# Which engine copies the transposed probabilities of odd tiles out of PSUM, in two attentions

**Profile.** The page is one execution under the profiler, slowest core; times in us unless marked ns, Lnnn a source line. Parts: engine busy times, 40 slices in busy tenths (PEclk is TensorE's granted clock), DMA queues, the critical chain, the costliest instruction groups (busy, mean ns, idle before and its releaser), DMA issues. The chain is left out here.

```text
span 5141.8 us, 95670 instructions
## 1 busy us (share of the span) xinstructions
PE 4498.3 (87%) x28016; PEld 2739.0 (53%) x28016; DVE 3027.7 (59%) x6096; ACT 2898.2 (56%) x4673; POOL 2098.6 (41%) x1240
## 2 busy tenths in 40 slices
PE   7747999999999999588788888888799999999799
PEld 3324555555555555355344444444456556655587
DVE  8757777777777777465688888888323222223100
ACT  2226988888888888244677777777322222222000
POOL 6538999999999999344100000000100000000121
PEclk9877999999999999788899999999899999999655
DMA  4542222222222122388311111111311011100352
GB/s 135 172 150 77 78 69 73 64 76 66 75 75 59 49 64 72 75 240 239 84 45 41 45 44 41 45 44 42 82 32 32 20 32 29 32 22 14 99 134 55
DMA packets 437127, 375.47 MB, mean 73 GB/s; under 512 B 228867, under 2 KB 340253, under 8 KB 437050
## 3 DMA queue, kind: packets, MB, share of 16 engines
q1 hardware_dynamic: 430362, 358.13, 25.0%
q0 software_dynamic: 6688, 16.41, 1.3%
HBM read 232.54 MB, written 142.34 MB: 73 GB/s over the span
## 5 line engine op out<-in xcount | busy, mean ns | idle before, releaser
L334 DVE CUSTOM_DVE_ANT_0 first_negated<-first_ps_scores,first_masks 128x1024 f32<-128x1024 f32 x768 | 934.6, 1221 | 378.3 <-PE first_ps_scores L247 226.3
L386 ACT ACTIVATE first_probs<-first_negated,first_row_min 128x1024 f32<-128x1024 f32 x768 | 905.4, 1179 | 153.0 <-DVE first_row_min L334 153.0
L259 PE MATMUL first_ps_probs_t<-first_ident,first_probs 128*128 128x128 f32 x6144 | 828.6, 278 | 108.2 <-ACT first_probs L386 57.3
L259 PEld LDWEIGHTS first_ps_probs_t<-first_ident,first_probs 128*128 128x128 f32 x6144 | 697.1, 142 | 361.3 <-issue 198.4
L897 POOL TENSOR_TENSOR lepe_total<-lepe_total,lepe_product 96x1024 f32<-96x1024 f32 x360 | 865.5, 2404 | 2.1
L887 POOL TENSOR_TENSOR lepe_product<-lepe_image,lepe_weights 96x1024 f32<-96x1024 f32 x360 | 698.9, 1943 | 25.9
L395 ACT COPY first_probs_t<-first_ps_probs_t 128x512 f32<-128x512 f32 x1152 | 644.7, 598 | 102.2 <-PE first_ps_probs_t L259 102.0
L334 DVE CUSTOM_DVE_ANT_0 second_negated<-second_ps_scores,second_masks 128x128 f32<-128x128 f32 (+7 forms) x768 | 568.0, 754 | 209.0 <-PE second_ps_scores L247 181.7
L386 ACT ACTIVATE second_probs<-second_negated,second_row_min 128x128 f32<-128x128 f32 (+7 forms) x768 | 591.2, 779 | 94.8 <-DVE second_row_min L334 79.6
L259 PE MATMUL second_ps_probs_t<-second_ident,second_probs 128*128 128x128 f32 x3456 | 520.4, 278 | 69.1 <-ACT second_probs L386 69.0
L247 PE MATMUL first_ps_scores<-first_keys,first_queries 96*128 96x512 bf16 x1536 | 465.7, 385 | 67.6 <-DMA first_keys<-split_k 60.6
(11 more groups left out here) (185 smaller groups left out, 5995.7 us busy)
## 6 DMA issues: line engine op xcount, KB each, us to landing
first_masks<-mask SPq DMA_DIRECT2D x96, 512.0 KB, 7.5
pf_w_in<-w_gate_up SPq DMA_DIRECT2D x32, 696.0 KB
split_k<-pa_parts SPq DMA_DIRECT2D x96, 192.0 KB
first_queries<-split_q SPq DMA_DIRECT2D x96, 192.0 KB, 2.6
first_keys<-split_k SPq DMA_DIRECT2D x96, 192.0 KB, 2.7
split_k<-pc_parts SPq DMA_DIRECT2D x96, 192.0 KB, 2.9
second_queries<-split_q SPq DMA_DIRECT2D x96, 192.0 KB
second_keys<-split_k SPq DMA_DIRECT2D x96, 192.0 KB
```

Of the source, the lines that this page charges most:

```text
L259: tr = nc.tensor.transpose(ps_probs_t[:, h % RING, (b - first) * P:(b - first + 1) * P], probs[:, i % 2, b * P:(b + 1) * P], ident[:, :])
L334: nc.vector.tensor_tensor_reduce(negated[:, i % 2, 0:wide], ps_scores[:, i % 2, 0:wide], added, -1.0, 3.0e38, ALU.add, ALU.min, row_min[:, ...
L386: nc.scalar.activation(probs[:, i % 2, 0:wide], negated[:, i % 2, 0:wide], ACT.Exp, bias=row_min[:, i % items:i % items + 1], scale=-1.0). ...
```

**Old kernel.**

| What | Value |
|---|---|
| Time, median of three runs | 5143.43 us (5131.45 to 5150.25) |
| Span of the profiled execution | 5141.8 us |
| Busy over the span | PE 4498.3, DVE 3027.7, ACT 2898.2, POOL 2098.6 us |
| First attention, the 200 us from 1000 to 1200 us | PE 186.31, DVE 150.91, ACT 179.74, POOL 189.63 us busy |
| Second attention, the 500 us from 2500 to 3000 us | PE 448.09, DVE 403.16, ACT 395.58, POOL 0.00 us busy |
| Clock granted to PE in both stretches | 1.00 of full speed |

**Reference program.**

```python
# first attention: a mask of 1024 x 1024 for each head, not causal
qk = jnp.einsum('bnld,bnmd->bnlm', qr, kr) + mask
attn = jax.nn.softmax(qk, axis=-1)
out = jnp.einsum('bnlm,bnmd->bnld', attn, vr)
...
# second attention: causal
scores = jnp.where(causal, scores, jnp.float32(-1000000000.0))
p = jax.nn.softmax(scores, axis=-1)
o = jnp.einsum('bhqk,bkhd->bqhd', p, v)
```

**Modification.** The list `on_vector` says for every half of a round whether DVE copies it (true) or ACT (false). Before, DVE copied the first half of every odd tile, and in the causal attention also the second half of the last tile of a unit. After, DVE copies every half of every odd tile.

```diff
-    on_vector = [i % 2 == 1 and (half == 0 or causal and i % TILES == TILES - 1) for i, half in halves]
+    on_vector = [i % 2 == 1 for i, half in halves]
```

**Forecast.** The prediction took TensorE to bound the first attention, busy 186 of 200 us. From 5143 us it added 29 us for DVE's extra copies and took off 10 us for ACT's relief: 5162 us, range 5110 to 5210.

**Effect.** Run time stayed within half a per cent, down by 0.24%.

| What | Before | After |
|---|---|---|
| Time, median of 20 runs | 5134.19 us (5124.88 to 5150.25) | 5125.02 us (5118.21 to 5136.42) |
| Ratio after to before, 95% interval | | 0.9976 (0.9968 to 0.9985) |
| Span of the profiled execution | 5141.8 us | 5119.8 us |
| First attention, first scores to last output | 401.19 to 2100.72: 1699.5 us | 395.12 to 2084.75: 1689.6 us |
| of it, first scores to first join | 71.7 us | 86.1 us |

The change makes the kernel 0.24% faster by the ratio, about 12 us; the two medians lie 9.2 us apart. The profiled executions differ by 22 us, but 10 us of that lies outside both attentions (6 us ahead of the first scores, 4 us between the attentions), where the program is the same; the two attentions differ by 9.9 and 2.6 us.

The account below looks back on a forecast made before the run.

Parts of the forecast that it names:

- a shorter ACT would give back at most 10 us: First attention: 384 PSUM copies leave ACT, 230 us less work there, yet at most 10 us gained.
- PE's visible wait of 0.59 us: First attention: the moved ACT copy lies beside TensorE's 0.59 us wait, not ahead of it, so little is gained.
- the listed waits of the transposes for the exponential, 49.3 us: First attention, profiled stretch: transposes wait 49.3 us for the exponential, all that a shorter ACT can give back.
- the one way to a faster kernel that the prediction allowed for: First attention: the 49 us of waits for the exponential do go, giving 5100 us; chance of faster 0.14.
- half of DVE's extra copies hide behind the products with the values: At tile ends DVE idles 1.64 us awaiting scores, hiding four of a round's eight extra copies.
- its 93%: First attention: DVE about 93% busy with the new copies, the strongest way to a clearly slower kernel.
- the stretch with the join and the normalisation lengthens by 0.6 us a round: Transposes there already wait for DVE's copy; one extra copy adds about 0.6 us a round, 29 us over 48 rounds.
- 29 us of loss: First attention, join and normalisation stretch: 48 rounds of 0.6 us longer waits for DVE's copy.
- a base of 5143 us: Whole kernel before the change: 5143 us, to which 29 us of loss and 10 us of gain were applied.
- one short copy of each unit: Second attention: only the two-block half of its sixth tile moves, 96 short copies, counted as nothing.
- The times it gave for a slower and a faster outcome, 5205 and 5100 us: Slower, 0.40: DVE delays masks and exponentials, 66 us, half the worst case; faster, 0.14: 49 us of exponential waits go.

**Why the prediction was wrong in its direction.**

The prediction forecast a loss of 19 us, and the change gained about 12. The main cause of the gain is that ACT was the engine PE waited for inside a round. Eight copies fewer on ACT brought exponentials and copies of partial sums forward, and a steady round of 16 tiles of the first attention fell from 34.51 to 33.81 us. Giving ACT eight idle copies of the same size in their place, with DVE's copies as in the change, brought the round to 34.71 us and the kernel to 5160.03 us, 0.39% slower than before. Shortening DVE's eight new copies from 0.69 to 0.16 us each gave 33.64 us. So ACT's relief is worth about 0.87 us a round, and DVE's copies cost 0.17 us of it.

- **That a shorter ACT would give back at most 10 us.** This step failed. 45 rounds times 0.87 us are 39 us. The prediction saw that the moved copy lay beside PE's visible wait of 0.59 us and not ahead of it, which is so: that wait only fell to 0.52 us. But the copy lay ahead of the next tile's exponential. Its transposes began 0.60 us after the scores ahead of them, and begin 0.44 us after them now. The prediction had no term for this, as it took the listed waits of the transposes for the exponential, 49.3 us, as all there was to win, and PE counts as busy during that loss. Those waits still stand at 44.1 us, so the gain did not come from their going, the one way to a faster kernel that the prediction allowed for. A second listed wait, of the product with the values after place 9 for ACT's copy of the partial sums, 0.28 us a round, was in the trace of before and was not counted; it is gone.
- **That half of DVE's extra copies hide behind the products with the values.** This held, and more than half hide: the eight extra copies cost 0.17 us a round in place of the forecast 0.6 us. DVE is 91% busy in a steady stretch (182.05 of 200 us), which the prediction's own figures give as well (its 93% is a slip), and yet it delays little.
- **That the stretch with the join and the normalisation lengthens by 0.6 us a round.** This failed in place and size. The stretch from the join to the product after place 9 became shorter, 9.86 to 9.57 us. The waits for DVE's copies lie elsewhere, at the first tile of a round. There 32 halves meet three PSUM banks, the count does not come out even, and a transpose waits for a copy of two halves before in place of three. That stretch grew from 8.22 to 8.38 us, and went back to 8.22 with DVE's new copies shortened.
- **What the prediction left out: the first and the last round.** It costed all 48 rounds alike. In these two DVE also makes 25 instructions of the convolution that POOL works on, and DVE has no room. They grew from 1.71 to 2.54 us in the mean of the first round's, and the two ends of the attention lost 14.4 and 8.7 us. With POOL held back until the first round's were done, they took 1.28 us and the loss at the start was 4.5 us. So some 10 us of the 14.4 us are waits of DVE for POOL's instructions. At the end of the attention the loss went the same way: with ACT given its idle copies, POOL was done ahead of eight of the last nine instructions, they took 1.27 us, and the end took 72.8 us in place of 82.1. No run changed the end by itself.

The forecast of 5162 us came from 29 us of loss that did not occur where it was put, and from 10 us of gain that were 39 us. Against the gain stood 45 x 0.17, about 8 us, and 23 us at the two ends: 31 us. That the losses come to about what the prediction had for them, 31 us for 29, is luck: three quarters of them lie in two rounds that it did not look at. What is left, 8 us by these rounded terms (and 1.2 us from one odd round of before), is the 9.9 us that the first attention got shorter, and with 2.6 us of the second it makes the measured 12 us. The forecast also stands on a base of 5143 us from three runs; with 20 runs the kernel before took 5134 us, so 9 us of the distance from 5162 to 5125 us are no error of the mechanism. The times it gave for a slower and a faster outcome, 5205 and 5100 us, are off by a few us (5143 + 66 is 5209 and 5143 - 49 is 5094), which changes nothing here. In the second attention one short copy of each unit moved; the prediction counted it as nothing. The second attention took 1156.9 to 1157.6 us in all four kernels with the change and 1160.2 us in both without it; its mechanism was not tried.

**What to carry to other kernels.**

Before an engine's work is judged to be off the path, follow it to the next instruction on its own list and see who starts on that one's end: a loss can stand between two instructions that both count as busy, so compare start-to-start times of like tiles and not only the listed waits. Cost the first and the last round of a loop by themselves where other work is put into them. Where a side task ends close to the main one, as POOL's convolution did here (9 us ahead of the changed attention), it caps what any further gain can bring.

**What the runs showed of the hardware.**

A DVE instruction that reads two SBUF tiles (the 96x1024 multiply-add) waited out the POOL multiplication or addition that was under way. With POOL idle it took 1.27 us; with POOL busy it ended some 1.1 us after the POOL instruction under way ended, up to 3.06 us after its own start in the first round, and a POOL addition that followed took 3.33 us in place of 2.37 us. The Trainium skill, SBUF — State Buffer, section "Who interferes with whom", says that a DVE instruction with two SBUF inputs contends with a GpSimd instruction that reads SBUF, that the shared port pair is an exclusive lock, and that issue order decides who blocks. By that rule the trace agrees in both directions, with 2.88 us on DVE and 3.33 us on POOL. In four of the first round's multiply-adds after the change the profile has DVE's start 0.02 to 0.04 us ahead of that of POOL's instruction, and DVE waited all the same; so close, the start that the profile shows does not tell who was first.

What was not expected is that the two engines had fallen into step. Before the change two tiles of DVE and two instructions of POOL took the same 6.13 us, and an addition of 0.6 us to DVE made it 8.3 us in the mean of the first round, since the next gap between POOL's instructions had been missed. DVE's copies from PSUM and its mask additions, with one SBUF input at most, were not slowed by POOL: 683 and 1221 ns beside it in the changed kernel, 682 and 1218 ns in the first round with POOL held back.
